# Six sandwich layers on eight cores: local-attention values projected once per tile of 128 tokens and spread by copies within SBUF

### What is the reference?

```python
def attn_layer(x, Wqkv, qs, ksc, Wo):
    q, k, v = split(x @ Wqkv)                  # 128 -> 3 x 1024, 16 heads of 64
    q, k = l2norm(q) * qs, l2norm(k) * ksc     # then a rotation by tables
    out = local_attention(q, k, v)             # softmax over 64 keys, masked to i-32 <= j <= i
    return out @ Wo

for i in range(6):
    x = attn_layer(shift_tokens(x), ...) + x
    x = ffn_layer(shift_tokens(x), ...) + x    # layer norm, W1, a * gelu(gate), W2
```

### What was edited?

The values are projected once for the 128 rows of the tile, by three matmuls of 128 rows instead of six of 96, two slots later than queries and keys. ScalarE evicts them into a new ring of six buffers (`raw`). Three DMA copies within SBUF per unit then put the rows of the two groups, and the 32 rows of the tile before, where the two groups read them (`vs`). The output product waits for a unit's copies, and ScalarE waits for the copies of an earlier unit before it writes a `raw` buffer. The copies are issued by the SyncE queue; the loads of layer l are issued between them, the projection weights behind the copies of unit 0 of layer l-1. The rounding of the next layer's first weight piece moves from slot 1 to slot 2, and the buffer of split activations `xw` has 128 columns instead of 160.

```diff
--- before.py
+++ after.py
@@ -48,13 +48,13 @@
 UNITS = DEPTH * UL
 GQ = P // 2
 GK = GQ + WIN
-KW = WIN + P
 
 WINDOW_SLOTS = (3, 2, 3, 2, 2)
 
-K_LAG, QT_LAG, S_LAG, MAX_LAG, EXP_LAG, RSUM_LAG, PROBS_LAG, PT_LAG, O_LAG, OT_LAG, Y_LAG, YW_LAG = (
-    1, 2, 3, 4, 4, 5, 5, 6, 6, 7, 7, 8)
-V_RING, ROT_RING, NORM_RING, Q_RING, SCORE_RING, PROB_RING, PT_RING, O_RING = 7, 3, 5, 2, 2, 3, 2, 2
+K_LAG, V_LAG, QT_LAG, S_LAG, MAX_LAG, EXP_LAG, RSUM_LAG, PROBS_LAG, PT_LAG, O_LAG, OT_LAG, Y_LAG, YW_LAG = (
+    1, 2, 2, 3, 4, 4, 5, 5, 6, 6, 7, 7, 8)
+RAW_RING, V_RING, ROT_RING, NORM_RING, Q_RING, SCORE_RING, PROB_RING, PT_RING, O_RING = 6, 5, 3, 5, 2, 2, 3, 2, 2
+COPY_TURNS = 3
 
 
 CHUNKS = [range(0, 2), range(2, 4), range(4, 5)]
@@ -120,7 +120,11 @@
         cols = sb("cols", [P, 3])
         xn = sb("xn", [P, ALL_TILES, D])
         scaled = sb("scaled", [P, TILES, D])
-        xnT = sb("xnT", [P, S])
+
+        raw_memory = sb("raw_memory", [P, RAW_RING * QC])
+        assert RAW_RING * QC >= S
+        raw = raw_memory[:].rearrange("p (r c) -> p r c", r=RAW_RING)
+        xnT = raw_memory[:, 0:S]
 
         vs_memory = sb("vs_memory", [P, V_RING * 2 * QC])
         qT = vs_memory[:, 0:S]
@@ -153,7 +157,7 @@
         fcols = sb("fcols", [P, 2, 3 + 2 * CH])
 
 
-        xw = sb("xw", [P, 2, 2, KW], F32R)
+        xw = sb("xw", [P, 2, 2, P], F32R)
         masks = sb("masks", [P, TILES, GK])
         square = sb("square", [P, 2 * QH, DH])
         sumsq = sb("sumsq", [P, ROT_RING, 2, 2 * QH])
@@ -191,6 +195,7 @@
         x_in = sems("x_in_first x_in_second")
         wqkv_in = [sem(f"wqkv_in_quad{j}") for j in range(QUADS)]
         attn_in = sems("attn_in_even attn_in_odd")
+        v_copied = [sem(f"v_copied_turn{i}") for i in range(COPY_TURNS)]
         tables_set, w_high, w_split, xw_high, xw_ready, w1_high, w1_split = sems(
             "tables_set w_high w_split xw_high xw_ready w1_high w1_split")
         ln_parts_done, ln_mv_done, ln_var_done, ln_rs_done = sems("ln_parts_done ln_mv_done ln_var_done ln_rs_done")
@@ -213,12 +218,19 @@
         up_done, gelu_done, hid_done, down_done = sems("up_done gelu_done hid_done down_done")
         z_straight, z_ps, z_ln, z_out = sems("z_straight z_ps z_ln z_out")
 
+        NCOPY = 3
+
+        def copied(u):
+
+            return v_copied[u % COPY_TURNS], (u // COPY_TURNS + 1) * NCOPY * 16
+
         NKV, NCONST, NATTN, NFFN = 4, 8, 3, 6 + 2 * CH
         NSET = 3
         WARM_UP = 10
+        ATTENTION_AT, FEED_FORWARD_AT = 6, 15
         PIECES = QUADS * 3
 
-        ROUND_SLOTS = (1, 2, 5, 6, 9, 9, 12, 13, 14, 14, 17, 17)
+        ROUND_SLOTS = (2, 2, 5, 6, 9, 9, 12, 13, 14, 14, 17, 17)
         SPLIT_SLOTS = (6, 6, 6, 6, 10, 10, 14, 15, 18, 18, 18, 18)
 
         W1_SLOTS = (2, 6)
@@ -302,7 +314,7 @@
             ):
                 sp.dma_start(dst, src).then_inc(consts_in, 16)
 
-            for l in range(DEPTH):
+            def load_quads(l):
                 for j in range(QUADS):
 
                     if l > 0:
@@ -310,6 +322,7 @@
                     sp.dma_start(wqkv[:, j], Wqkv[l].rearrange(
                         "p (s j n) -> p j s n", s=3, j=QUADS)[:, j]).then_inc(wqkv_in[j], 16)
 
+            def load_attention(l):
                 wait(sp, y_done, (l - 1) * TILES)
                 wait(sp, tables_set, (l - 1) * TILES)
                 for dst, src in (
@@ -319,6 +332,7 @@
                 ):
                     sp.dma_start(dst, src).then_inc(attn_in[l % 2], 16)
 
+            def load_feed_forward(l):
                 wait(sp, w1_split, l)
                 wait(sp, x_ready, (l - 1) * NCH)
                 for dst, src in (
@@ -334,6 +348,34 @@
                         k = 3 + side * CH + c
                         sp.dma_start(fcols[0:cn, l % 2, k:k + 1],
                                      col(b1[l, side * HID + c0:side * HID + c0 + cn])).then_inc(ffn_in, 16)
+
+            def copy_values(u):
+
+                t, r = u % UL // QUADS, u % V_RING
+                done, _ = copied(u)
+                sp.wait_ge(v_kept, u + 1)
+                sp.dma_start(vs[0:GK, r, 1, :], raw[GQ - WIN:P, u % RAW_RING, :]).then_inc(done, 16)
+                sp.dma_start(vs[WIN:GK, r, 0, :], raw[0:GQ, u % RAW_RING, :]).then_inc(done, 16)
+                if t > 0:
+                    sp.dma_start(vs[0:WIN, r, 0, :], raw[P - WIN:P, (u - QUADS) % RAW_RING, :]).then_inc(done, 16)
+                else:
+                    sp.dma_start(vs[0:WIN, r, 0, :].rearrange("p (j c n) -> p j c n", j=QUADS, c=2),
+                                 k_sb[0:WIN, :, :, 0:WIN]).then_inc(done, 16)
+
+            load_quads(0)
+            load_attention(0)
+            load_feed_forward(0)
+            sp.wait_ge(memory_set, NSET)
+            for u in range(UNITS):
+                copy_values(u)
+                l, m = u // UL + 1, u % UL
+                if l < DEPTH:
+                    if m == 0:
+                        load_quads(l)
+                    if m == ATTENTION_AT:
+                        load_attention(l)
+                    if m == FEED_FORWARD_AT:
+                        load_feed_forward(l)
 
             for c, tiles in enumerate(CHUNKS):
                 sp.wait_ge(z_out, c + 1)
@@ -461,7 +503,7 @@
 
                 l, t = divmod(g, TILES)
                 side = g % 2
-                columns = X[:, t * P:t * P + KW]
+                columns = X[:, WIN + t * P:WIN + (t + 1) * P]
                 if step == 0:
                     if l == 0:
                         dve.wait_ge(a_x, 1 if t == 0 else 2)
@@ -811,10 +853,11 @@
                                bias=fcols[0:cn, l % 2, 3 + CH + k:4 + CH + k]).then_inc(gelu_done, 1)
 
             def keep_v(n):
-                if (u := unit(n, 0)) is not None:
+                if (u := unit(n, V_LAG)) is not None:
                     act.wait_ge(v_done, u + 1)
-                    act.activation(vs[:, u % V_RING].rearrange("p g c -> p (g c)"), VP_PS[0:GK, :],
-                                   ACT.Copy).then_inc(v_kept, 1)
+                    if u >= RAW_RING - QUADS:
+                        act.wait_ge(*copied(u - (RAW_RING - QUADS)))
+                    act.activation(raw[:, u % RAW_RING, :], VP_PS[:, 0:QC], ACT.Copy).then_inc(v_kept, 1)
 
             def keep_o(n):
                 if (u := unit(n, OT_LAG)) is not None and scalar_keeps_o(n):
@@ -832,6 +875,8 @@
                 w = tiles * P
                 act.wait_ge(x_ready, (DEPTH - 1) * NCH + c + 1)
                 wait(act, z_ps, c - 1)
+                for u in range(UNITS - COPY_TURNS, UNITS):
+                    act.wait_ge(*copied(u))
                 for side in range(2):
                     rows = slice(64 * side, 64 * side + 64)
                     last = act.activation(straight[rows, c % 2, 0:w],
@@ -941,10 +986,10 @@
                 last.then_inc(a_out_ps, 1)
             transposes(xn, 0, LOCAL[0], F_PS[0], a_xn2, a_xn2T_ps)
 
-            def split_product(dst, g, window, l, j, columns):
+            def split_product(dst, g, l, j, columns):
 
                 for i, (part, w) in enumerate(((0, wqkv_hi), (0, wqkv_lo), (1, wqkv_hi))):
-                    last = pe.matmul(dst, xw[:, g % 2, part, window],
+                    last = pe.matmul(dst, xw[:, g % 2, part, :],
                                      w[:, l % 2, j, columns].rearrange("p a n -> p (a n)"),
                                      start=(i == 0), stop=(i == 2))
                 return last
@@ -1018,7 +1063,7 @@
                         pe.wait_ge(w_split, l * PIECES + (j + 1) * 3)
 
                     wait(pe, rot_done, u)
-                    split_product(QK_PS[:], u // QUADS, slice(WIN, KW), l, j, slice(0, 2)).then_inc(proj_done, 1)
+                    split_product(QK_PS[:], u // QUADS, l, j, slice(0, 2)).then_inc(proj_done, 1)
                 if (f := chunk(n, 3)) is not None:
                     up(f, 1)
                 if (f := chunk(n, 4)) is not None:
@@ -1028,7 +1073,7 @@
                 if (u := unit(n, PT_LAG)) is not None:
                     pe.wait_ge(probs_done, u + 1)
 
-                    wait(pe, v_kept, through(n - 1, 0))
+                    wait(pe, v_kept, through(n - 1, V_LAG))
                     if n > UNITS:
                         wait(pe, pT_kept, u)
                     for h in range(QH):
@@ -1065,16 +1110,13 @@
                     last.then_inc(s_done, 1)
                 if n < UNITS and (f := chunk(n, 3)) is not None:
                     up(f, 2)
-                if (u := unit(n, 0)) is not None:
+                if (u := unit(n, V_LAG)) is not None:
                     l, t, j = parts(u)
 
                     wait(pe, pT_kept, through(n, PT_LAG))
                     if n <= PT_LAG:
                         wait(pe, v_kept, u)
-                    for g in range(2):
-                        last = split_product(VP_PS[0:GK, g * QC:(g + 1) * QC], u // QUADS,
```

(4 more changed lines are left out.)

### What does the profiler show before the change?

How to read it: one execution, slowest core, us unless ns; L and a number is a source line. 1 busy time by engine, 2 the same in 40 slices (tenths; PEclk the granted TensorE clock), 3 DMA queues, 4 the chain that set the end, 5 groups by cost and what they waited for, 6 DMA issues and landing times. The chain is left out here.

```text
span 712.7 us, 19638 instructions; the slowest of 8 cores (700.4 to 712.7 us)
## 1 busy us (share of the span) xinstructions
PE 631.9 (89%) x6948; PEld 525.9 (74%) x6948; DVE 618.7 (87%) x2538; ACT 577.0 (81%) x1761; POOL 535.3 (75%) x593
## 2 busy tenths in 40 slices
PE   5568999999999999889989889989889989899984
PEld 5346788888777778677878777878677878778863
DVE  3687999888999988899988999998999998989845
ACT  1336788888988979888979888989888989999981
POOL 1457898688779878779878779878779877779621
PEclk9756888888999999999999999999999999999995
DMA  6520200100121100111100111100110000000000
GB/s 179 155 56 2 53 24 1 46 1 2 34 45 33 46 2 2 34 32 46 46 2 2 35 31 47 41 7 3 35 31 3 1 3 1 3 1 2 3 1 19
DMA packets 31446, 19.82 MB, mean 28 GB/s; under 512 B 10358, under 2 KB 30452, under 8 KB 31348
## 3 DMA queue, kind: packets, MB, share of 16 engines
q1 hardware_dynamic: 31348, 18.56, 9.6%
HBM read 18.23 MB, written 0.33 MB: 26 GB/s over the span
## 5 line engine op out<-in xcount | busy, mean ns | idle before, releaser
L947 PE MATMUL bank<-wqkv_hi,xw 128*128 128x512 f32 x720 | 228.0, 359 | 48.9 <-DVE rot_memory L651 43.3
L876 ACT ACTIVATE probs<-scores,nbias,rnorm 128x96 f32<-128x96 f32 x480 | 218.2, 464 | 4.4 <-DVE nbias L603 4.0
L734 POOL TENSOR_TENSOR rnorm<-sumsq,half_neg 128x8 f32<-128x8 f32 x120 | 202.0, 1684 | 0.0
L947 PEld LDWEIGHTS bank<-wqkv_hi,xw 128*128 128x128 f32 x720 | 123.6, 179 | 82.2 <-issue 38.3
L712 POOL TENSOR_TENSOR probs<-probs,rsum 128x384 f32<-128x384 f32 x120 | 100.2, 835 | 97.3 <-DVE rsum L566 96.8
L827 ACT ACTIVATE square<-bank 128x512 f32<-128x512 f32 x120 | 71.5, 596 | 72.2 <-PE bank L947 71.6
L947 PE MATMUL bank<-wqkv_lo,xw 128*128 128x512 f32 x360 | 118.8, 330 | 0.0
L725 POOL TENSOR_TENSOR rot_memory<-rot_memory 128x256 f32<-128x256 f32 x120 | 91.1, 759 | 11.7 <-DVE rot_memory L651 11.7
L561 DVE TENSOR_REDUCE sumsq<-square 128x8 f32<-128x512 f32 x120 | 81.9, 683 | 16.2 <-ACT square L827 14.5
L876 ACT ACTIVATION_READ_ACCUMULATOR probs<-scores,nbias,rnorm 128x1 f32 x480 | 94.4, 197 | 0.0
L583 DVE CUSTOM_DVE_ANT_0 scores<-bank,masks 128x96 f32<-128x96 f32 x480 | 91.3, 244 | 0.7 <-PE bank L1062 0.7
(11 more groups left out here) (107 smaller groups left out, 1232.7 us busy)
## 6 DMA issues: line engine op xcount, KB each, us to landing
wqkv<-in_Wqkv SPq DMA_DIRECT2D x24, 384.0 KB, 4.1
wo<-in_Wo SPq DMA_DIRECT2D x6, 512.0 KB, 4.0
w<-in_W SPq DMA_DIRECT2D x6, 341.0 KB
w<-in_W SPq DMA_DIRECT2D x6, 128.0 KB
rotary_sb<-in_rotary SPq DMA_DIRECT2D x1, 640.0 KB, 5.8
resid<-in_x SPq DMA_DIRECT2D x2, 256.0 KB, 4.6
fcols<-in_b SPq DMA_DIRECT2D x30, 0.5 KB
out_x<-xn SPq DMA_DIRECT2D x2, 128.0 KB, 2.0
```

Of the source, the lines that this page charges most:

```text
L734: pool.tensor_tensor(rnorm[:, u % NORM_RING, :], sumsq[:, r, 1, :], half_neg[:, 0:2 * QH], ALU.pow).then_inc(rnorm_done, 1)
L876: last = act.activation(probs[:, u % PROB_RING, h, :], scores[:, u % SCORE_RING, h, :], ACT.Exp, bias=nbias[:, u % SCORE_RING, h:h + 1], s ...
L947: last = pe.matmul(dst, xw[:, g % 2, part, window], w[:, l % 2, j, columns].rearrange("p a n -> p (a n)"), start=(i == 0), stop=(i == 2))
```

### How fast was the old version?

| | |
|---|---|
| time, median of 3 runs | 710.05 us (709.84 to 711.04) |
| profiled execution, span of the slowest core | 712.7 us |
| profiled execution, spans of the 8 cores | 700.4 to 712.7 us |
| TensorE busy | 631.9 us (89%) |
| VectorE busy | 618.7 us (87%) |
| ScalarE busy | 577.0 us (81%) |
| GpSimd busy | 535.3 us (75%) |
| DMA | 19.82 MB, 31,446 packets |

### What was expected?

VectorE was taken to set the pace in slots without feed-forward work, with only its waits on ScalarE and TensorE open to shortening. Relief and weight-load stalls summed as 710 - 24 + 15 = 701 us, range 686 to 719.

### What happened to the run time?

New time over old: 1.0483, so slower.

The changed kernel takes 744.08 us (743.06 to 747.16) against 710.05 us: a ratio of 1.0483, 95% interval 1.0458 to 1.0508, 34 us slower where 9 us faster was forecast. Times here are medians over all executions of a kernel, while ratios and intervals leave out those in which the cores of one die ran slow, so two medians can go with one ratio. TensorE and ScalarE did lose work. On the slowest cores of the two profiled executions, both at a granted clock of 0.923, TensorE is busy for 594.6 us, 37.3 us less where 48 us were counted, and ScalarE for 551.2 us, 25.8 us less where 25 us were counted.

The account below looks back on a forecast made before the run.

Parts of the forecast that it names:

- 48 us were counted: TensorE: three of six value products fewer per unit, 0.4 us each, 48 us of work over 120 units.
- 25 us were counted: ScalarE: value eviction of 0.38 us instead of 0.59 us per unit, 25 us of work over 120 units.
- The stall: VectorE waiting for the next layer's weights, issued behind unit 0's copies: 20 us in five layers, 15 us after recovery.
- five stalls of about 4 us: VectorE, one stall in each of five layers while a late weight load lands in 4.1 us: 20 us.
- a quarter would be recovered: TensorE and ScalarE run ahead during the stalls, so of 20 us only 15 us is lost.
- the prediction's own other way: Waits shrink by a third only, five stalls count in full: 710 - 10 + 20 = 720 us; slower given 0.32.
- had the rounding begin before the eviction: In the slot shown, VectorE's rounding started at 303.97, before ScalarE's eviction at 304.41.
- The relief: Less value work on TensorE and ScalarE shortens VectorE's waits for them: 24 us off the end.
- most of the 30 us of waits: VectorE's waits on ScalarE and TensorE in 600 us of layers: 24 us saved, savings adding up along late slots.
- waits for gates: VectorE waiting for late gates, 2.9 us in 120 us; part of the waits that relief could shorten.
- Waits for squares: VectorE waiting for late squares, 3.1 us in 120 us; part of the waits that relief could shorten.
- charged nothing: The copies have four slots before the values are read, so they were given no cost.

### Why was the prediction wrong?

**The main cause.** The change made the kernel 34 us slower, 744.1 us against 710.05 us, because it put the next layer's weight loads into the SyncE queue behind the copies of a layer's first unit, too late for the slot in which VectorE rounds them. VectorE stood five times for these loads, in the profiled execution 34.4 us in all on the slowest core and 27.6 us in the median of the cores. With the same kernel and only the loads issued some three slots earlier the time was 708.3 us (ratio to before 0.9981, interval 0.9951 to 1.0011). In the kernel before, with the loads late and nothing else changed, it was 739.8 us. So the place of the loads accounts for the rise, from both sides.

**The stall was seen, but sized too low: 15 us where 36 us was measured** (744.1 with late loads less 708.3 with early ones). The mechanism in the prediction was right: loads issued after the eviction in the very slot that needs them. Its term of five stalls of about 4 us, of which a quarter would be recovered, failed at three points. Even the prediction's own other way, all five stalls in full and a relief of 10 us, came to 720 us, 24 us too low.

- It took the load's landing time, 4.1 us, for the whole stall. In one stall on the slowest core the eviction starts at 274.37 and VectorE goes on at 280.55: 0.4 us of eviction, 1.9 us in which the queue issues three copies one after another (0.52, 0.60 and 0.66 us), and 3.9 us to the landing. Of these 6.2 us VectorE stood 5.67. The prediction had the rounding begin before the eviction, but read that from another slot of the layer; here VectorE came to it 0.5 us after the eviction began. The five stalls of that core were 5.6 to 8.5 us; over all cores and layers the median is 5.5 us (4.3 to 8.5). With the loads late in the kernel before, without copies ahead of them, it is 4.0 us. The longest stalls are those in which the first load itself landed late: it released VectorE 3.4 to 7.6 us after its issue, 3.8 us in the median of 40. The Trainium skill, page "DMA: Bandwidth & Descriptors", section "Issuing engines are not separate DMA queues", calls the time of initiating a DMA usually small relative to the DMA itself; here the three copies took 1.9 us to issue, half of the 3.9 us of landing that followed, and in series with it.
- A quarter was to be recovered because the other engines run ahead meanwhile. The runs showed the reverse. With late loads the median core took 734.8 us in the profiled execution, with early ones 702.1 us; that is 32.7 us more, and the five stalls are only 27.6 us of it. In the fourth layer the slot right behind the stall took 5.5 us instead of 4.2 us (median of the cores).
- The clock was left out. TensorE stood too, for 5.7 us in that stall, and its granted clock then fell to the lower of its two levels, 1.2 instead of 2.4 GHz: 0.61 on average over the slot behind one stall, in which TensorE was busy throughout, and 0.50 to 0.72 behind all 40 stalls of the changed kernel (five layers, eight cores). With the loads late in the kernel before, one layer on one core kept its clock at 1.00 through a stall of 3.6 us and lost 3.5 us; the layer before it, on the same core, had a stall of 3.8 us, a clock of 0.60 in the slot behind it and of 0.80 five slots later, and lost 6.8 us. So in that layer the low clock cost nearly as much as the wait. The Trainium skill, page "TensorE: Matmul & The Clock Gate", section "HAM oscillation — how this bites in real kernels", describes this case, a wait for a DMA after which the matmuls start cold; the traces agree, for the mean clock of the slot behind was below 1.00 after 79 of the 80 stalls of the two kernels with late loads, and the one layer that kept its clock shows that it need not happen each time.

**The relief was sized at 24 us and is worth at most 3.** With half of the value product and of its eviction left out, and neither copies nor later loads, the kernel took 709.7 us (ratio 0.9981, interval 0.9957 to 1.0006, which is 3.1 us faster to 0.4 us slower). By the pages of the slowest cores TensorE was busy 34 us less in that run (48 us were counted) and ScalarE 25 us. The failed step is "most of the 30 us of waits, since late slots follow each other and the savings add up along them". They do not add up: on one core the 14 waits for gates from 150 to 640 us (second layer into the sixth) fell from 14.5 to 11.5 us with the relief, 0.2 us each, which is the shortening of one eviction. Waits for squares rose from 6.0 to 8.8 us on that core. By slots at a granted clock of 1.00, three in which ScalarE is busy throughout became 0.2 us shorter, one became 0.5 us shorter, five others 0.1 to 0.2 us, the slot behind the first of the three became 0.2 us longer, and ten did not change: 1.7 us per layer of 106.1 us, by estimate 10 us in six layers, where 24 us were forecast. Why the slot behind became longer is not shown.

**Most of that gain went back into the clock.** On average over the cores only 0.1 us of the 1.7 us per layer was left in the profiled execution. On one and the same chip the mean granted clock over all cores was 0.959 in 18 executions of the kernel before and 0.938 in 9 with the relief alone. In the traces of one core, slots of 7.11 and 4.19 us at a clock of 1.00 became 7.79 and 4.70 us at 0.85 and 0.89. Those two are 1.2 us lost in one layer. That the clock fell because TensorE had less to do fits the busy times but was not tested by itself. The page "Perfetto Trace Analysis" of the Trainium skill, section "Identifying the Most-Contended Engine", says that the busy share of matmuls is not a good measure of how close a kernel is to its roofline, the best that the chip could do. The traces agree: the share of the kernel before was 89% on a core at a granted clock of 0.923 and 87% on one at 0.967, above and below the 87% and 88% of VectorE there, and taking a twentieth of this time away bought 3 us at most.

**The copies were rightly charged nothing,** apart from the 1.9 us that three of them put ahead of the loads in each stall. With the loads early, all 360 copies and values two slots later, the kernel is as fast as with the relief alone (708.3 and 709.7 us).

**What stays open.** On the median core the stalls are 27.6 of 32.7 us, which leaves some 5 us, an estimate, for all else, the slow clock behind them above all. On the slowest core, which sets the time, they are 34.4 of 38.2 us (741.3 with late loads less 703.1 with early ones). These are single profiled executions, and the parts differ from core to core and layer to layer.

### What carries over to other kernels?

When an issue of a load moves in a queue, write down the slot in which it is issued and the slot that first needs it, and sum the chain between them: the wait that gates it, every issue ahead of it, and its landing. A load needs a lead of at least that sum, and here three slots of lead returned everything that was lost. Read the order of wait and use in the very slot that the load is for. Work taken from engines that an almost full third engine paces was worth little here, 1.7 us of a layer of 106.1 us at full clock; look for the slots in which the relieved engine is busy throughout, and do not add up savings across slots that meet at the pacing engine.

### What did the runs show of the hardware?

- A copy within SBUF of 96, 64 or 32 KB mostly took 0.5 to 0.7 us of the queue to issue (median 0.58 us; 4% of the 2,880 copies of the changed kernel took longer, up to 2.1 us) and about 2 us to land (medians 1.9 to 2.1 us). With the loads early, 23 MB more of DMA traffic left no trace in the time (708.3 against 710.2 us).
- After a stall of VectorE of 3.2 to 8.5 us (in the one shown TensorE stood for 5.7 us too) the mean granted clock of the next slot was below 1.00 in 79 of 80 cases, 0.50 to 0.72 in the changed kernel; in the kernel before, without stalls, it was below 0.95 in 5 of 40. Five slots further on it was below 0.95 in 20 of 40 layers of the changed kernel and in 32 of 40 with the loads late in the kernel before, against 11 of 40 with the loads early and 8 of 40 in the kernel before; such slots took 4.8 to 5.9 us instead of 4.0 to 4.2 us.
- Less matmul work went with a lower mean granted clock in an otherwise unchanged kernel on the same chip, 0.938 against 0.959.
